# Five key groups turned by VectorE, split loads between the chunks, and a reordered ending

**Trace summary.** One profiled execution on the slowest core, in us unless ns is written; L12 is line 12 of the kernel. 1 busy time (PEld: TensorE's weight loads), 2 busy tenths in 40 slices (PEclk: granted clock), 3 DMA queues, 4 the chain that ended last, 5 costly groups with the idle time before them and its releaser, 6 DMA issues. The chain is left out here.

```text
span 359.8 us, 5533 instructions
## 1 busy us (share of the span) xinstructions
PE 322.9 (90%) x1998; PEld 179.9 (50%) x1998; DVE 158.6 (44%) x349; ACT 92.4 (26%) x213; POOL 77.8 (22%) x84
## 2 busy tenths in 40 slices
PE   0997987989998799999999999999889997789993
PEld 1786654623544554354564354653434777633330
DVE  3205248505344657265467425541453555125331
ACT  1233210235112443411436321251401600010110
POOL 4000022640013400220700112302321600501212
PEclk9999999989999999999999999999999999999998
DMA  7999999999999904999930999630595061550010
GB/s 259 385 322 178 193 379 321 188 207 387 368 180 172 152 0 175 366 320 189 187 49 4 338 373 220 220 132 0 211 422 244 2 232 59 159 195 30 28 54 9
DMA packets 54694, 71.14 MB, mean 198 GB/s; under 512 B 2791, under 2 KB 33543, under 8 KB 53649
## 3 DMA queue, kind: packets, MB, share of 16 engines
q1 hardware_dynamic: 53120, 66.09, 68.1%
q0 software_dynamic: 1552, 4.78, 3.7%
HBM read 67.71 MB, written 3.67 MB: 198 GB/s over the span
## 5 line engine op out<-in xcount | busy, mean ns | idle before, releaser
L1159 PE MATMUL ST<-CTX_sb,PR_sb 128*64 128x512 f32 (+1 forms) x208 | 49.4, 617 | 2.4 <-ACT PR_sb L328 2.4
L765 DVE STREAM_TRANSPOSE CT_sb<-FF_sb 128x1024 f32<-128x1024 f32 x30 | 35.3, 1219 | 23.4 <-DMA FF_sb<-ctx 18.1
L1134 PE MATMUL SC<-CT_sb,qcurP_sb 128*64 128x256 f32 x240 | 31.5, 389 | 3.7 <-DVE CT_sb L765 3.7
L1159 PEld LDWEIGHTS ST<-CTX_sb,PR_sb 128*64 128x64 f32 (+1 forms) x208 | 14.5, 140 | 26.9 <-issue 24.8
L1054 PE MATMUL TR<-ident_sb,CTX_sb 128*128 128x128 f32 (+1 forms) x176 | 22.5, 269 | 4.3 <-ACT CT_sb L321 2.4
L1054 PEld LDWEIGHTS TR<-ident_sb,CTX_sb 128*128 128x128 f32 (+1 forms) x176 | 18.2, 142 | 12.0 <-issue 6.0
L1134 PEld LDWEIGHTS SC<-CT_sb,qcurP_sb 128*64 128x64 f32 x240 | 15.2, 136 | 16.5 <-issue 6.1
L1059 PE MATMUL A<-AW_sb,normT_sb 128*128 128x512 f32 x48 | 22.0, 600 | 0.0
L321 DVE COPY CT_sb<-TR 128x512 f32<-128x512 f32 (+1 forms) x22 | 14.2, 644 | 15.7 <-PE TR L1054 14.7
L494 POOL TENSOR_TENSOR rn_sb<-ss_sb,nhalf_sb 128x16 f32<-128x16 f32 x4 | 11.6, 2907 | 40.3 <-DVE ss_sb L842 40.3
L321 ACT COPY CT_sb<-TR 128x512 f32<-128x512 f32 (+1 forms) x22 | 12.0, 546 | 28.4 <-PE TR L1054 28.4
(11 more groups left out here) (242 smaller groups left out, 494.5 us busy)
## 6 DMA issues: line engine op xcount, KB each, us to landing
CTX_sb<-ctx SPq DMA_DIRECT2D x24, 1024.0 KB, 9.8
FF_sb<-ctx SPq DMA_DIRECT2D x32, 256.0 KB, 7.7
FF_sb<-ctx SPq DMA_DIRECT2D x56, 128.0 KB, 6.6
CTX_sb<-wgu SPq DMA_DIRECT2D x4, 1024.0 KB, 9.8
CTX_sb<-wdn SPq DMA_DIRECT2D x5, 512.0 KB, 12.6
FF_sb<-wgu SPq DMA_DIRECT2D x2, 1024.0 KB, 6.5
rows<-XR_sb SPq DMA_DIRECT2D x3, 512.0 KB, 10.1
CTX_sb<-ctx SPq DMA_DIRECT2D x8, 130.0 KB
```

Of the source, the lines that this page charges most:

```text
L765: v.transpose(ctxT[:, pos % 2, k, :, :].rearrange("p c (b r) -> p b c r", r=Q), split[:, k, at:at + BLOCKS, :].rearrange("p b (c r) -> p b ...
L1134: last = t_.matmul(out[q, :], (qcurP if split_group else qcur)[:, c, q], ctxT[:, pos % 2, k, c, 0:n], start=(c == 0), stop=(c == DC - 1))
L1159: last = t_.matmul(ST[q, :], probs[0:w, t, q], ctxb[0:w, k, t, :], start=(t == 0), stop=(t == KT - 1))
```

**Old kernel.**

| what | value |
|---|---|
| median time | 362.3 us |
| profiled execution | 361.52 us, span 359.8 us |
| granted TensorE clock, mean | 0.991 |
| TensorE busy | 322.9 us (90%) |
| VectorE busy | 158.6 us (44%) |
| ScalarE busy | 92.4 us (26%) |
| transposes of context tiles on TensorE | 176 |
| turns of key groups on VectorE | 30, 1219 ns each, 35.3 us |
| first loop pair, scores and sums | 88.5 to 148.5 us |
| last weighing ends, ending, experts start | about 254.5, about 306.7 us |

**Reference program.**

```python
# x: 8 x 64 x 512, ctx: 8 x 1601 x 512, float32
x = x + xattn(layernorm(x), ctx)     # one head of 512: softmax(q k^T / sqrt(512)) v
x = x + attn(layernorm(x))           # 16 heads of 32, sigmoid in place of softmax
x = x + ffn(layernorm(x))            # top 1 of 8 experts, gated, 512 -> 256 -> 512

# attn
q, k = l2norm(xn @ Wq), l2norm(xn @ Wk);  v = x @ Wv
res = sigmoid((q k^T - 0.29514) * 15)
out = ((res * (q . gq) * (k . gk)) v) @ Wo + bo
```

**Patch.** In pairs 1 to 3 VectorE turns the groups 1 to 5 (before: 0, 1, 3, 5), and TensorE turns 0 and 6 (before: 2, 4, 6). Pair 0 still has three groups on VectorE, now 1, 2, 3. The queue loads chunk 0 and chunk 1 of a pair, then the split copies of groups 4 and 5, and then chunks 3 and 2; before, it loaded chunks 0 to 3 and then the split copy of group 5. Each chunk of the weighing now waits for its own load. In the ending the last pair's steps come first, its `v` comes after `k` into a PSUM bank of its own, and its row tiles lie in QK. The step `gT` is parted into `bd` and `gT`, and `q` starts on each normalized part as it comes.

```diff
-SLOT_OF = {0: 0, 1: 1, 3: 2, 5: 0}
-SPLIT_PARTS = ((0, 1), (3,), (5,))
+SLOT_OF = {1: 0, 2: 1, 3: 2, 4: 0, 5: 1}
+SPLIT_PARTS = ((1, 2), (3,), (4,), (5,))
...
-FIRST = Order((2, 4, 5, 6, 0, 1, 3), (0, 1, 3))
-NEXT = Order((0, 1, 2, 3, 5, 4, 6), (0, 1, 3, 5))
+FIRST = Order((0, 4, 5, 6, 1, 2, 3), (1, 2, 3))
+NEXT = Order((1, 2, 0, 3, 4, 5, 6), (1, 2, 3, 4, 5))
...
-             8: ("turn",), 9: ("align0",), 10: ("align1",), 11: ("gT",), 12: ("col",)}
+             8: ("turn",), 9: ("align0",), 10: ("align1",), 11: ("bd", "gT"), 12: ("col",)}
...
-ENDING = ((_L, "sum"), (_B, "align0"), (_B, "align1"), (_L, "on"), (_B, "gT"), (_B, "col"), (_L, "y"), (_L, "stats"),
-          (_L, "norm"), (_B, "o"), (_L, "a2"), (_B, "hnorm"), (_L, "v"), (_L, "q"), (_L, "graw"), (_L, "k"), (_B, "h"),
-          (_L, "kT"), (_L, "turn"), (_L, "align0"), (_L, "align1"), (_L, "gT"), (_L, "col"), (_B, "route"), (_L, "o"),
-          (_B, "rank"), (_L, "hnorm"), (_L, "h"), (_L, "route"), (_L, "rank"))
-
-FILL = {(_L, "k"): 3, (_L, "turn"): 7, (_L, "align1"): 4, (_L, "gT"): 4, (_L, "col"): 2, (_L, "o"): 14, (_L, "h"): 4,
-        (_L, "route"): 3, (_L, "rank"): 4}
+ENDING = ((_L, "sum"), (_B, "align0"), (_L, "on"), (_B, "align1"), (_B, "bd"), (_L, "y"), (_L, "stats"), (_B, "gT"),
+          (_B, "col"), (_L, "norm"), (_L, "a2"), (_L, "q"), (_L, "graw"), (_L, "k"), (_L, "v"), (_L, "kT"), (_L, "turn"),
+          (_L, "align0"), (_L, "align1"), (_L, "bd"), (_B, "o"), (_L, "gT"), (_L, "col"), (_B, "hnorm"), (_L, "o"),
+          (_B, "h"), (_L, "hnorm"), (_B, "route"), (_L, "h"), (_B, "rank"), (_L, "route"), (_L, "rank"))
+
+FILL = {(_B, "col"): 10, (_L, "a2"): 4, (_L, "turn"): 4, (_L, "col"): 4, (_B, "h"): 6, (_B, "route"): 4, (_L, "h"): 4,
+        (_L, "rank"): 4}
...
+        a2_l, sq_l, qh_l, kh_l = (QK[:, i * D:(i + 1) * D] for i in range(4))
...
+        def v_bank(p):
+            return SC[:, 0:D] if is_last(p) else places_of(p)[5][:, :]
...
+            def load_pair(p):
+
+                load_chunk(p, 0)
+                load_chunk(p, 1)
+                sp.wait_ge(s["keysT_made"], split_turned(p, 2))
+                settle(sp)
+                load_split(p, 2)
+                load_split(p, 3)
+                load_chunk(p, 3)
+                load_chunk(p, 2)
...
-            def last_split(p):
-
-                sp.wait_ge(s["keysT_made"], split_turned(p, 1))
-                settle(sp)
-                load_split(p, 2)
-
             with sp.Fori(1, PAIRS - 1) as p:
-                last_split(p)
                 load_x(p)
                 next_split(p)
                 load_pair(p + 1)
                 store_rows(p - 1)
-            last_split(PAIRS - 1)
...
-                elif (p, step) == (PAIRS - 1, "hnorm"):
+                elif (p, step) == (PAIRS - 2, "rank"):
...
                 for c in range(DC):
-                    last = t_.matmul(bank[:, :], left[:, c, :], right[:, c, :], start=(c == 0), stop=(c == DC - 1))
+                    if made is not None:
+                        pe.wait_ge(s["normT_made"], made + c + 1)
+                    last = t_.matmul(bank, left[:, c, :], right[:, c, :], start=(c == 0), stop=(c == DC - 1))
...
-                    for k in range(2):
-                        pe.wait_ge(s_ctx[k][0], 16 * p + 16)
+                for k in range(2):
+                    pe.wait_ge(s_ctx[k][c], 16 * p + 16)
...
                 elif step == "k":
-                    pe.wait_ge(s["v_moved"], p + 1)
-                    project(A0, normT, awk).then_inc(s["k_made"], 1)
+                    if not is_last(p):
+                        pe.wait_ge(s["v_moved"], p + 1)
+                    project(A0[:, :], normT, awk).then_inc(s["k_made"], 1)
```

More of the change, by code:

```diff
@@ L67 @@
 ROWV = 2 * D + 2 * HD
-STEPS = ("sum", "on", "y", "stats", "norm", "a2", "v", "q", "graw", "k", "kT", "turn", "align0", "align1", "gT", "col", "o",
+STEPS = ("sum", "on", "y", "stats", "norm", "a2", "v", "q", "graw", "k", "kT", "turn", "align0", "align1", "bd", "gT", "col", "o",
          "hnorm", "h", "route", "rank")
 BY_SCORES = {0: ("sum",), 1: ("on",), 2: ("y",), 3: ("stats",), 4: ("norm",), 5: ("a2",), 6: ("v", "q", "graw", "k"), 7: ("kT",),
-             8: ("turn",), 9: ("align0",), 10: ("align1",), 11: ("gT",), 12: ("col",)}
+             8: ("turn",), 9: ("align0",), 10: ("align1",), 11: ("bd", "gT"), 12: ("col",)}
 BY_MAX = ("o",)
@@ L174, in program @@
         xrow, x1_own, a2, sq, vs_own, qh, kh = (tile(n) for n in ("xrow", "x1", "a2", "sq", "vs", "qh", "kh"))
-        on = sq
         rawT_own, normT_own = (sb(n, [P, DC, P]) for n in ("rawT", "normT"))
-        gq, gqT = kh, qh[:, :].rearrange("p (c n) -> p c n", c=DC)
         x1_l, vs_l = (CT[:, NT * P + i * D:NT * P + (i + 1) * D] for i in range(2))
@@ L240, in places_of, with rows_of, gates_of @@
             return x1_own, vs_own, rawT_own, normT_own, XR_own, AB[0], AB[1]
+        def rows_of(p):
+            return (a2_l, sq_l, qh_l, kh_l) if is_last(p) else (a2[:, :], sq[:, :], qh[:, :], kh[:, :])
+        def gates_of(p):
+            return rows_of(p)[3], rows_of(p)[2].rearrange("p (c n) -> p c n", c=DC)
+        def v_bank(p):
+            return SC[:, 0:D] if is_last(p) else places_of(p)[5][:, :]
         def gate_up(f):
@@ L359, in next_split, with load_chunk @@
                 load_split(p + 1, 0)
-            def load_pair(p, order=range(NCH)):
-                for c in order:
-                    earlier(sp, "pv_chunk", NCH * (p - 1) + c + 1)
-                    for k in range(2):
-                        load_ctx(2 * p + k, k, c)
+            def load_chunk(p, c):
+                earlier(sp, "pv_chunk", NCH * (p - 1) + c + 1)
+                if not isinstance(p, int):
+                    settle(sp)
+                for k in range(2):
+                    load_ctx(2 * p + k, k, c)
+            def load_pair(p):
+                load_chunk(p, 0)
+                load_chunk(p, 1)
+                sp.wait_ge(s["keysT_made"], split_turned(p, 2))
+                settle(sp)
+                load_split(p, 2)
+                load_split(p, 3)
+                load_chunk(p, 3)
+                load_chunk(p, 2)
             def load_weight(dst, name, signal):
@@ L390, in _ @@
             load_x(0)
-            load_pair(0, (1, 2, 3))
+            for c in (0, 2, 3):
+                load_chunk(0, c)
             load_split(0, 0)
@@ L397, in _ @@
             load_weight(awk, "awk", "ak_in")
-            load_pair(0, (0,))
+            load_chunk(0, 1)
             load_weight(wv, "wv", "wv_in")
@@ L483, in attention @@
                 x1, vs, rawT, normT, XR, A0, A1 = places_of(p)
+                a2, sq, qh, kh = rows_of(p)
+                gq, gqT = gates_of(p)
                 if step == "norm":
@@ L626, in attention @@
                     act.wait_ge(s["pv_chunk"], NCH * (p + 1))
-                    a.activation(on[:], ST[:, :], ACT.Identity, scale=esum[:, NCH + 1:NCH + 2]).then_inc(s["on_made"], 1)
+                    a.activation(sq, ST[:, :], ACT.Identity, scale=esum[:, NCH + 1:NCH + 2]).then_inc(s["on_made"], 1)
                 elif step == "on":
@@ L637, in attention @@
                     act.wait_ge(s["ratio_made"], p + 1)
-                    a.activation(vs[:, :], A0[:, :], ACT.Identity, scale=ratio[:, 0:1]).then_inc(s["v_moved"], 1)
+                    a.activation(vs[:, :], v_bank(p), ACT.Identity, scale=ratio[:, 0:1]).then_inc(s["v_moved"], 1)
                 elif step == "q":
                     act.wait_ge(s["q_made"], p + 1)
-                    a.activation(sq[:], A1[:, :], ACT.Square).then_inc(s["q_sq"], 1)
+                    a.activation(sq, A1[:, :], ACT.Square).then_inc(s["q_sq"], 1)
                 elif step == "k":
                     act.wait_ge(s["k_made"], p + 1)
-                    a.copy(kh[:], A0[:, :]).then_inc(s["k_moved"], 1)
+                    a.copy(kh, A0[:, :]).then_inc(s["k_moved"], 1)
                     act.wait_ge(s["ssq"], p + 1)
-                    a.activation(sq[:], A0[:, :], ACT.Square).then_inc(s["k_sq"], 1)
+                    a.activation(sq, A0[:, :], ACT.Square).then_inc(s["k_sq"], 1)
                 elif step == "graw":
@@ L658, in attention @@
                     act.wait_ge(s["gates_made"], p + 1)
-                    a.copy(gq[:, :].rearrange("p (h d) -> p h d", h=HEADS),
+                    a.copy(gq.rearrange("p (h d) -> p h d", h=HEADS),
                            gates[:, 0:HEADS].unsqueeze(2).to_broadcast([P, HEADS, HD])).then_inc(s["gq_made"], 1)
@@ L795, in heads @@
             def heads(x):
-                return x[:, :].rearrange("p (h d) -> p h d", h=HEADS)
+                return x.rearrange("p (h d) -> p h d", h=HEADS)
             links_made = [ATT_LINKS * (PAIRS - 2)]
@@ L829, in attention @@
                     dve.wait_ge(s["pow1"], p + 1)
-                    v.tensor_scalar(a2[:], x1[:, :], mv[:, 0, 0:1], rstd[:, 1:2], ALU.subtract, ALU.mult).then_inc(s["a2_made"], 1)
```

(29 more changed lines are left out.)

**Predicted.** TensorE, busy 90% of the span, was taken to bound the pairs. Transposes 6 us, less 1 for VectorE, plus 1.5 for loads and 1.5 for the ending, sum to 8 us: 354.3 us, range 350.5 to 358.8.

**Effect.** The edit saved 3.0% of the run time.

The changed kernel takes 350.88 us (median of four runs, 349.09 to 352.35) against 362.27 us before: a ratio of 0.9703, 95% interval 0.9661 to 0.9745, that is 3% faster. The profiled execution has a span of 347.4 us against 359.8 us. The last row of each pair's weighing (the matmuls into ST) cuts both traces into stages; a mark is the start of the row plus its duration, and for the last mark the start of the spare matmuls behind the tokens.

A forecast was written before the change was run, and what follows sets the result against it.

The forecast's parts named there:

- The loads ordered by need: First loop pair: groups 4 and 5 loaded ahead of chunks 2 and 3 give back about 1.5 us of TensorE's gaps.
- The transposes: Pairs 1 to 3: tiles 8 and 9 leave TensorE, about 2 us a pair, 6 us in three pairs.
- 1 us off for VectorE: Later pairs: VectorE's turn of group 5 now stands in front of the scaling of the alignments, a 1 us loss.
- The ending: Reordered steps of the last pair and the other pair: net gain 1.5 to 2 us, entered as 1.5 us.
- The first step: Ending: the last pair's value projection, ahead of the other pair's gT and col, starts about 2.3 us earlier.
- the second: Ending: with q and k before v the alignments gain about 1 us more.
- The other pair's output projection: Ending: its 3.6 us now stand between the alignments and the last col, so about 1.5 us of gain remains there.
- The power on GpSimd: Ending: it came 1.4 us late behind the other pair's rank; that delay goes.
- The other pair's routing on VectorE: Ending: after the power is moved ahead, this routing costs about 1 us.
- The way to a slower kernel: Loop pairs: VectorE waits some 4 us for groups 1 and 2 in two pairs, ending gains nothing: about 365 us.

The follow-up runs named there:

- the chunks first: Changed kernel with all four chunks of a pair loaded before the split copies of groups 4 and 5 again: 355.88 us, ratio 0.9821.
- y behind: Changed kernel with the other pair's alignments, gT and col put back ahead of the last pair's turn and y: 353.98 us, ratio 0.9781.

**Why the prediction was near in its time and wrong in its terms.**

The forecast was 354.3 us, a sum of 8 us of gain; the kernel takes 350.88 us. No single cause carries the gain: **loads that come in time in the first loop pair, the key tiles taken off TensorE in all three later pairs, and the reordered ending each give about 3 us**, 3.45, 3.30 and 3.14 us, together the 9.9 us that the stages of the two traces show. The parting between the first two is worked out from the stages: what pair 1 gained above pair 2 is put down to the loads. The runs that moved one thing alone show 2.48 us of the first part (1.79 us when it was taken back), 2.51 us of the second and all of the third.

1. **The loads ordered by need: mis-sized, 1.5 us forecast.** The split copies that VectorE turns were to come ahead of the last two context chunks, and TensorE was to get back part of two idle gaps in pair 1, the first pair of the loop. Before, pair 1 took 61.03 us and pair 2 58.06 us; after, 56.62 and 57.10 us. Pair 1 went from 2.97 us longer than pair 2 to 0.48 us shorter, so 3.45 us were its alone. VectorE had sat 6.25 us for a split copy queued behind all four context chunks, and the sum of squares for q stood behind that turn in its order. With the load order alone put into the kernel before, that wait went and in the trace pair 1 took 58.55 us, 2.48 us less; the whole times, which spread more than that, show no such gain (ratio 1.0003, 0.9958 to 1.0048). With the old load order in the changed kernel a wait of 6.21 us came back and pair 1 took 58.41 us, 1.79 us more. The remaining 0.97 us go to the order of the groups, by the trace: with the loads alone TensorE still waited 0.75 us for chunk 1, where the changed kernel needs chunk 0. That order wasn't tried by itself. I had counted only part of TensorE's two gaps, 1.5 of 2.7 us, and had not seen the wait for chunk 1. The Trainium skill, in "DMA: Bandwidth & Descriptors", section "Queues, rings and completion order", says that each DMA engine works through an issuing engine's descriptors in the order of their ring; the runs agree: with the copies behind all four chunks VectorE waited 6.21 us for them, with two chunks put behind the copies 1.74 us.

2. **The transposes: the step that failed.** The step was that TensorE bounds the later pairs, so that all the time taken off it comes back: 6 us for three pairs, two rows of about 1 us in each, and 1 us off for VectorE. The gain was 0.96 us in pair 2, as much put down to pair 1, and 1.38 us in pair 3, 3.30 us in all. With two rows of spare transposes put back at the same place the pairs grew by 0.57, 0.57 and 1.37 us. In pairs 1 and 2 TensorE stood at that place shortly before a bound of another kind: between its turn of q and `col`, the product of the gated result with the values, the steps of the attention hand over from TensorE to ScalarE (masks), to VectorE (scaling, gates), and back. Without the transposes TensorE waited 0.64, 0.22 and 0.29 us there; with them these waits were gone. A busy TensorE had hidden a chain that was only about half a microsecond shorter: that stretch took 9.50 us with the spare transposes and 8.93 us without. In pair 3 TensorE waited 0.63 us for VectorE's turn of group 5 instead, and with the spare transposes that wait was gone. (What pairs 1 and 2 gained beyond 0.57 us, 0.39 us each, came with the moves of these tiles: before, TensorE waited 0.33 us in pair 2 for ScalarE to clear a bank for tile 9.) That VectorE's turn of group 5 (2.36 us at 114.10 in pair 1) stands ahead of the scaling was foreseen, but 1 us was all that was taken off for the three pairs together; the freed time lost is about 2.6 us (5.9 less 3.30). The scaling began as soon as that turn had ended, 1.36 us after the alignments that it scales, so the turn has a part in the waits for VectorE; how much of the 2.6 us is its and how much the masks', no run separates. The Trainium skill, in "VectorE: DVE Perf Modes", section "The three transpose paths", has TensorE's transposes go to PSUM and VectorE's, in blocks of 32 x 32, to SBUF. The trace agrees: the turns write the key tile directly, at 1.2 us each, and VectorE's moves out of PSUM fall from 22 to 16.

3. **The ending: its steps as forecast, its losses too high, 1.5 us forecast, 3.14 us measured.** The old order put back in the changed kernel gave an ending of 50.46 us against 47.32 us. The first step came out: y, the last pair's value projection, was to start 2.3 us earlier and did so by 2.35 us, and with the start of the ending alone put back (the other pair's alignments, `gT` and `col` ahead of the last pair's y) it grew by 2.47 us. So did the second: v behind k was to give about 1 us, and v put ahead again cost 1.10 us. The other three terms are read from the two traces, by how far the changed kernel is ahead at each step, and weren't tried by themselves. The other pair's output projection ahead of the last `col` takes part of it back, but less than I thought: at the alignments the changed kernel is 3.4 us ahead, at `col` 2.1 us, so it costs 1.3 us and not the 1.8 that were forecast. The power on GpSimd, no longer behind the other pair's rank, brings 1.3 us (forecast 1.4): the lead at the last routing is 3.5 us. The other pair's routing on VectorE then costs 0.35 us and not 1. Each of the two losses was rated 0.5 to 0.65 us too high, and of the net 1.5 to 2 us I had put the lower end into the sum.

4. **The way to a slower kernel did not come.** I had named late split copies of groups 1 and 2 as the risk, with some 4 us of waiting in two pairs. VectorE did wait for them ahead of pairs 2 and 3, but only 0.77 and 0.56 us, and TensorE had the weighing to do meanwhile: no wait of TensorE on them is in the trace.

That the sum came near is in part luck: the errors of points 1 and 3 (1.95 and 1.64 us too low) outweigh that of point 2 (1.7 us too high). What is left of the difference between 9.9 us and the measured 11.4 us lies ahead of pair 1 and, as far as the traces show, is no effect of the change: the profiled execution took 85.00 us there, but those of five variants with the same code 87.71 to 87.83 us, and the kernel before 87.69 us. Two of the four runs of the changed kernel, 352.29 and 352.35 us, are just 9.9 us below the median before; the other two, 349.09 (the profiled one) and 349.48 us (without a trace), are the ones that draw the median down.

**What to carry to other kernels.**

An engine that is busy without gaps can still sit just ahead of a chain of other engines: count what of the freed time the chain between two fixed points of the stage leaves, and put the work back as spare work to measure it (here 1.95 us freed, 0.57 us gained). When loads share one queue, queue them by the time of their first use, and compare the first trip of a loop with the second: here nearly all of the 2.97 us that the first took more were loads that came late. In a tail of two interleaved chains, write down the lead of the longer chain at each handover, for what stands behind another step in an engine's order moves with it.

**What the runs showed of the hardware.**

The granted clock of TensorE falls for some microseconds in pair 0 in every trace, but not at the same place: in the kernel before and five variants between 74 and 90 us (0.89 to 0.91), in the changed kernel between 50 and 74 us (0.86), with the loads alone between 62 and 74 us (0.72). By windows of the kernel before (window, its length, busy time with count, granted clock as a share of 2.4 GHz, DMA share, GB/s):

```profile
50.00:62.00 12.00, 8.32 (x83) 1.00 0.96 348
...
62.00:74.00 12.00, 10.43 (x57) 0.98 1.21 195
...
74.00:90.00 16.00, 16.00 (x77) 0.91 1.10 310
```

and of the changed kernel:

```profile
50.00:62.00 12.00, 9.34 (x84) 0.86 1.02 348
...
62.00:74.00 12.00, 11.76 (x54) 0.86 1.24 187
...
74.00:90.00 16.00, 16.00 (x77) 1.00 1.09 324
```

A mean of 0.86 to 0.91 is a stretch partly at 1.2 GHz. In the changed kernel's profiled run the fall came earlier: the matmuls that bring in the queries took 7.10 us in place of 5.41, the first weighing 3.65 us in place of 5.35, and TensorE's wait of 1.55 us on ScalarE ahead of it shrank to 0.24 us. The keys' scores that the fall slowed wait 1.03 and 0.57 us for VectorE's turns in the kernel before, so there it cost next to nothing. This stage came out 2.69 us shorter, but about 1.1 us of it were there before the fall: the first projection took 6.89 us in place of 7.77, and the second started at 18.23 us in place of 19.30. An earlier fall alone does not shorten the stage: with the loads alone it took 88.03 us. What sets the moment wasn't tried. A second fall showed near the end in four variants. With the chunks first, in the window at 300 us,

```profile
300.00:310.00 10.00, 8.15 (x53) 0.86 0.74 250
```

where the spare matmuls behind the tokens took 8.48 us in place of 5.83 and the experts' stage 56.63 us in place of 54.7; with v ahead of q and k they took 8.73 us. With the transposes put back and with y behind, the window from 290 to 300 us had a mean of 0.83, and they took 6.41 us. These falls are of the size of the effects under study, so stages at the same clock were compared, and not whole times.
